# An attention and Fourier-mixing block: turns as transposes of paired tiles, and four changes of order and engine beside them

### What is the reference?

```python
def attention(x, w_qkv, w_o):                    # per image: n = 1024 tokens, c = 192
    q, k, v = split_heads(x.reshape(8, n, c) @ w_qkv)          # 12 heads, hd = 16
    attn = softmax(einsum('bhqd,bhkd->bhqk', q, k) * hd ** -0.5)
    out = einsum('bhqk,bhkd->bhqd', attn, v)
    return merge_heads(out) @ w_o

def mixer(x, w1, b1, w2, b2, bias_w, bias_b):    # 4 blocks of 48 channels
    bias = x @ bias_w.T + bias_b
    xr, xi = rfftn(x, axes=(1, 2))               # 32 x 17 frequencies
    r1, i1 = relu(complex_block_mul(xr, xi, w1) + b1)
    r2 = r1 @ w2[0] - i1 @ w2[1] + b2[0]
    i2 = r2 @ w2[1] + i1 @ w2[0] + b2[1]
    return irfftn(complex(r2, i2)) + bias

x = x + attention(group_norm(x))
x = x + mixer(group_norm(x))
```

### What was edited?

- `turn` makes four transposes of 128 x 128 (two token tiles side by side) in place of eight matmuls with 64 columns of weights. For this the token tiles lie in pairs (t, t + 4) in `x_in` and `x1`: `place` says where, and an image is loaded by two transfers.
- In a step, each score tile of the first half goes ahead of its max tile and each of the second half behind it; the turn of the maxima (and `split_shift` on VectorE) moves from the step's end to behind the weighted sum, and its entry in the ring with it.
- In the body, `normalise` goes from VectorE to GpSimd. In prologue and tail it stays on VectorE.
- In the prologue, `groups` moves up to `ident` among the constants and both are loaded first; the weights are loaded without waiting for the image, the rest of the constants behind them; the 18 copies that arrange `w_qk` go from GpSimd to ScalarE, behind the third turn; the matmuls that keep TensorE busy all read `inv_all`.

```diff
@@ ring_order
         out += pieces_at(u, START) + [("max", u, 0), ("max", u, 1)]
-        out += pieces_at(u, MID) + [("max", u, 2), ("max", u, 3)]
         if u in SHIFT_AT:
             out.append(("turned", u))
+        out += pieces_at(u, MID) + [("max", u, 2), ("max", u, 3)]
@@ build
+        def place(t):
+            half, n = divmod(t, NT // 2)
+            return 2 * n + half
+        def follow_at(b, u, prep, post):
+            return ([(0, b + 1, *what) for what in PREP_FOLLOW.get(u, []) if prep]
+                    + [(1, b - 1, *what) for what in POST_FOLLOW.get(u, []) if post])
+        def load_image(eng, b):
+            for half in range(2):
+                t = slice(NT // 2 * half, NT // 2 * (half + 1))
+                eng.dma_start(x_in[:, half::2, :], image(x, b)[:, t, :]).then_inc(x_loaded, 16)
@@ sync, prologue
-                at, n = where["ident"]
-                sp.dma_start(cst[:, at:at + n], consts[:, at:at + n]).then_inc(constants_loaded, 16)
-                sp.dma_start(x_in[:, :, :], image(x, 0)).then_inc(x_loaded, 16)
+                n = sum(where["groups"])
+                sp.dma_start(cst[:, 0:n], consts[:, 0:n]).then_inc(constants_loaded, 16)
+                load_image(sp, 0)
...
-                sp.wait_ge(x_loaded, 16)
                 for rows in halves_of:
                     sp.dma_start(w_raw[rows, :, :], w_rows[:, :, 0:2 * C]).then_inc(weights_loaded, 16)
-                sp.dma_start(cst[:, n:n_const], consts[:, n:n_const]).then_inc(constants_loaded, 16)
                 for rows in halves_of:
                     sp.dma_start(wv[rows, :, :], w_rows[:, :, 2 * C:3 * C]).then_inc(weights_loaded, 16)
+                sp.dma_start(cst[:, n:n_const], consts[:, n:n_const]).then_inc(constants_loaded, 16)
                 load_x(1)
@@ gpsimd
+            def normalise(which, b, k):
+                what = (xt, xt1)[which]
+                pool.wait_ge(calc_done[which], CALCS * (b + 1))
+                nc.gpsimd.tensor_scalar(what[:, k, :], what[:, k, :], calc[:, which, 8, 0:1],
+                                        calc[:, which, 9, 0:1], ALU.mult,
+                                        ALU.subtract).then_inc(normed[which], 1)
...
+                    for which, image_no, kind, k in follow_at(b, u, prep, post):
+                        if kind == "normalise":
+                            normalise(which, image_no, k)
@@ scalar (the same copies leave gpsimd's prologue)
+            def arrange_weights():
+                act.wait_ge(weights_loaded, 16 * 4)
+                for c in range(THIRDS):
+                    for group in range(2 * NG):
+                        src = w_raw[:, c, 64 * group:64 * (group + 1)]
+                        nc.scalar.copy(
+                            w_qk[:, c, 64 * group:64 * (group + 1)].rearrange("p (r d h) -> p r d h", r=2, h=2),
+                            src.rearrange("p (h r d) -> p r d h", h=2, r=2)).then_inc(qk_weights, 1)
...
                     prep_piece(0, kind, k, early_bank(no))
+                    if (kind, k) == ("turn", 2):
+                        arrange_weights()
@@ vector, body
                     for tile in tiles[:2]:
                         take_max(*tile)
+                    if u in shift_steps(prep):
+                        split_shift(*next_half(b, u), turned_in(b, u))
...
                     for tile in tiles[2:]:
                         take_max(*tile)
-                    if u in shift_steps(prep):
-                        split_shift(*next_half(b, u), turned_in(b, u))
@@ tensor
             def turn(bank_, src, third):
                 for t in range(NT // 2):
-                    for half in range(2):
-                        last = mm(bank_[ROWS * half:ROWS * (half + 1), P * t:P * (t + 1)],
-                                  src[:, t + NT // 2 * half, third::THIRDS], ident,
-                                  start=True, stop=True)
+                    both = src[:, 2 * t:2 * t + 2, :].rearrange("p t n -> p (t n)")
+                    last = nc.tensor.transpose(bank_[:, P * t:P * (t + 1)], both[:, third::THIRDS], ident)
                 return last
@@ tensor, body
                     pieces(u, START)
+                    score_tile(b, g, s, 0)
                     for tile in tiles[0:1]:
                         max_tile(b, u, *tile)
-                    score_tile(b, g, s, 0)
+                    score_tile(b, g, s, 1)
                     for tile in tiles[1:2]:
                         max_tile(b, u, *tile)
-                    score_tile(b, g, s, 1)
...
+                    if u in shift_steps(prep):
+                        turn_shift(b, u, *next_half(b, u))
                     pieces(u, MID)
-                    score_tile(b, g, s, 2)
                     for tile in tiles[2:3]:
                         max_tile(b, u, *tile)
-                    score_tile(b, g, s, 3)
+                    score_tile(b, g, s, 2)
                     for tile in tiles[3:]:
                         max_tile(b, u, *tile)
-                    if u in shift_steps(prep):
-                        turn_shift(b, u, *next_half(b, u))
+                    score_tile(b, g, s, 3)
```

More of the change, by code:

```diff
@@ L248, in constants @@
     sign[BS:CH] = -1
-    parts = {"ident": np.eye(P), "fw": fw, "iw": iw, "fh": fh.reshape(P, P) / SIDE,
+    parts = {"ident": np.eye(P), "groups": groups, "fw": fw, "iw": iw, "fh": fh.reshape(P, P) / SIDE,
              "fh7": fh7.reshape(P, C) / SIDE, "ih": ih.reshape(P, P), "ih7a": ih7a.reshape(P, P),
-             "ih7b": ih7b, "groups": groups, "sign": sign}
+             "ih7b": ih7b, "sign": sign}
     where, at = {}, 0
@@ L563, in normalise_tokens @@
             t = slice(4 * half, 4 * half + 4)
+            kept = slice(half, NT, 2)
             if n == 0:
@@ L568, in normalise_tokens @@
             if n in (0, 2):
-                ops.tensor_tensor(tok_n[:, t, :], x1[:, t, :],
+                ops.tensor_tensor(tok_n[:, t, :], x1[:, kept, :],
                                   affine[:, 0:1, :].broadcast_to([P, 4, C]),
@@ L577, in normalise_tokens @@
             if n in (4, 5):
-                ops.tensor_tensor(x1[:, t, :], x1[:, t, :],
+                ops.tensor_tensor(x1[:, kept, :], x1[:, kept, :],
                                   bias_all[:, :].unsqueeze(1).broadcast_to([P, 4, C]),
@@ L649, in load_x @@
                 after(sp, prep_made, N_PREP * (b - 1) + PREP_NO["turn", 2] + 1)
-                sp.dma_start(x_in[:, :, :], image(x, b)).then_inc(x_loaded, 16)
+                load_image(sp, b)
             def load_residual(b):
@@ L893, in prologue @@
                 nc.gpsimd.memset(v_aug[:, :, :, :, HD:HD + 1], 1.0).then_inc(cleared, 1)
[L894 to L900, removed]
                 for kind, k in PREP:
@@ L1119, in post_piece @@
                         post_taken(dve, b - 1, "idftw", 3)
-                    nc.vector.tensor_tensor(x1[:, t, :], bank_[:, 0:C], x_res[:, t, :],
+                    nc.vector.tensor_tensor(x1[:, place(t), :], bank_[:, 0:C], x_res[:, t, :],
                                             ALU.add).then_inc(done, 1)
@@ L1124, in post_piece @@
                     dve.wait_ge(tokens_done, TOKEN_OPS * b + 5 + k % 2)
-                    nc.vector.tensor_tensor(x1[:, t, :], bank_[:, 0:C], x1[:, t, :],
+                    nc.vector.tensor_tensor(x1[:, place(t), :], bank_[:, 0:C], x1[:, place(t), :],
                                             ALU.add).then_inc(done, 1)
@@ L1133, in post_piece @@
                                             bank_[:, 0:2 * C].rearrange("p (t n) -> p t n", t=2),
-                                            x1[:, 2 * k:2 * k + 2, :],
+                                            x1[:, place(2 * k):place(2 * k) + 3:2, :],
                                             ALU.add).then_inc(done, 1)
@@ L1163, in signs @@
                 dve.wait_ge(mixer_loaded, MIXER_LOADS)
+                dve.wait_ge(constants_loaded, 32)
                 sign = const("sign", CH)
@@ L1201, in body @@
                         take_max(*tile)
-                    if u in shift_steps(prep):
-                        split_shift(*next_half(b, u), turned_in(b, u))
                     if first and u == SIGNS_AT:
                         signs()
[L1206 to L1211, removed]
+                    for which, image_no, kind, k in follow_at(b, u, prep, post):
+                        if kind != "normalise":
+                            follow(which, image_no, kind, k)
                     if not (first and g == 0):
@@ L1391, in prep_piece @@
                     if k == 0:
-                        pe.wait_ge(x_loaded, 16 * (b + 1))
+                        pe.wait_ge(x_loaded, 32 * (b + 1))
                     last = turn(bank_, x_in, k)
@@ L1512, in prologue @@
                         prep_taken(pe, 0, *PREP[no - EARLY_BANKS])
-                    if kind == "mean":
-                        pe.wait_ge(constants_loaded, 32)
```

(7 more changed lines are left out.)

### What does the profiler show before the change?

The page is one execution under the profiler, slowest core; times in us unless marked ns, Lnnn a source line. Parts: engine busy times, 40 slices in busy tenths (PEclk is TensorE's granted clock), DMA queues, the critical chain, the costliest instruction groups (busy, mean ns, idle before and its releaser), DMA issues.

```text
span 1466.2 us, 27125 instructions
## 1 busy us (share of the span) xinstructions
PE 1402.4 (96%) x9852; PEld 668.4 (46%) x9852; DVE 1153.8 (79%) x2123; ACT 1010.8 (69%) x2018; POOL 187.9 (13%) x277
## 2 busy tenths in 40 slices
PE   7899989999999999999999999999999999999977
PEld 4434333444444444444545454444445454434454
DVE  4788888997799878987799878988799878988041
ACT  1166777777767777777777777677777777677712
POOL 2000000040011200140001300140010400040000
PEclk8699999999999999999999999999999999999999
DMA  6610321233530533323422524324432424311323
GB/s 127 88 25 11 79 73 34 52 91 67 109 84 22 106 85 75 74 73 76 104 74 45 107 68 88 80 58 78 109 71 43 87 74 85 88 33 44 82 44 89
DMA packets 100605, 106.35 MB, mean 73 GB/s; under 512 B 24760, under 2 KB 77560, under 8 KB 100472
## 3 DMA queue, kind: packets, MB, share of 16 engines
q1 hardware_dynamic: 98584, 102.98, 32.6%
q10 hardware_dynamic: 1888, 1.63, 0.6%
HBM read 26.99 MB, written 6.67 MB: 23 GB/s over the span
## 4 chain that ended last, share of the span: by engine, by line
PE 81%; DVE 10%; issue 2%; ACT 2%; DMA 1%; POOL 1%; ACTq 0%; SPq 0%; DVEq 0%; POOLq 0%
PE o_acc L1317 23%; PE ring L1293 16%; PE scores L1255 15%; PE ring L1340 10%; DVE row_max L1053 8%; PE ring L1329 3%; PE ring L1451 2%; PE ring L1444 2%; PE ring L1438 2%; PE ring L1357 2%; PE ring L1430 2%; PE ring L1457 1%; DVE qk_parts L1106 1%; ACT probs L941 1%; PE scores L1340 1%
## 5 line engine op out<-in xcount | busy, mean ns | idle before, releaser
L1053 DVE TENSOR_REDUCE row_max<-ring 128x1 f32<-128x512 f32 x1536 | 973.4, 682 | 173.1 <-PE ring L1293 166.9
L941 ACT ACTIVATE probs<-scores 128x512 f32<-128x512 f32 x1536 | 830.0, 599 | 253.9 <-PE scores L1255 252.4
L1293 PE MATMUL ring<-k_stack,q_stack 48*128 48x512 f32 x1536 | 597.3, 465 | 27.8 <-DVE row_max L1053 17.1
L1255 PE MATMUL scores<-q_stack,k_stack 50*128 50x512 f32 x1536 | 598.3, 462 | 1.3 <-ACT probs L941 1.2
L1317 PE MATMUL o_acc<-probs,v_aug 128*18 128x512 f32 x3072 | 406.2, 601 | 4.7 <-ACT o_raw L949 3.6
L1255 PEld LDWEIGHTS scores<-q_stack,k_stack 50*128 50x128 f32 x1536 | 244.3, 185 | 312.6 <-ACT probs L941 298.2
L1293 PEld LDWEIGHTS ring<-k_stack,q_stack 48*128 48x128 f32 x1536 | 248.3, 187 | 153.3 <-DVE row_max L1053 103.9
L584 POOL TENSOR_TENSOR inv_all<-o_raw,inv_all 128x1024 f32<-128x1024 f32 x23 | 54.5, 2371 | 565.0 <-DMA inv_all<-inv_rows 565.0
L1317 PEld LDWEIGHTS o_acc<-probs,v_aug 128*18 128x18 f32 x3072 | 52.0, 96 | 124.1 <-issue 83.8
L1340 PE MATMUL ring<-xt,w_qk 64*128 64x256 f32 x540 | 69.2, 385 | 0.8 <-DVE xt L1092 0.8
L1340 PEld LDWEIGHTS ring<-xt,w_qk 64*128 64x128 f32 x540 | 54.2, 189 | 11.8 <-DVE row_max L1053 3.8
(11 more groups left out here) (159 smaller groups left out, 1020.2 us busy)
## 6 DMA issues: line engine op xcount, KB each, us to landing
k_stack<-qk_parts SPq DMA_DIRECT2D x144, 128.0 KB, 4.4
q_stack<-qk_parts SPq DMA_DIRECT2D x285, 64.0 KB, 2.2
inv_all<-inv_rows SPq DMA_DIRECT2D x23, 512.0 KB
rows_b<-rows_a SPq DMA_DIRECT2D x122, 96.0 KB, 3.0
x_in<-in_x_dram SPq DMA_DIRECT2D x8, 768.0 KB, 5.3
x_res<-in_x_dram SPq DMA_DIRECT2D x8, 768.0 KB, 5.3
spec_b<-spec_a SPq DMA_DIRECT2D x60, 102.0 KB, 2.3
o_t<-inv_all SPq DMA_DIRECT2D x184, 32.0 KB, 2.3
```

Of the source, the lines that this page charges most:

```text
L941: nc.scalar.activation(probs[:, GH * (s % 2) + h, :], scores[:, n % SCORE_BANKS, :], ACT.Exp, scale=SCALE).then_inc(probs_made, 1)
L1053: nc.vector.tensor_reduce(row_max[:, which, m:m + 1], max_bank(b, g, unit, i), AX.X, ALU.max).then_inc(max_taken, 1)
L1255: mm(scores[:, n % SCORE_BANKS, :], k_stack[rows, 2 * g + hp, P * kt:P * (kt + 1)], q_stack[rows, g, half, hp, :], start=True, stop=True). ...
L1293: mm(max_bank(b, g, unit, i), q_stack[rows, g, half, hp, P * qt:P * (qt + 1)], k_stack[rows, 2 * g + hp, HALF * which:HALF * (which + 1)], ...
```

### How fast was the old version?

| what | value |
|---|---|
| time, median of 3 runs | 1471.29 us (1470.57 to 1473.84) |
| profiled execution: time, span | 1468.0 us, 1466.2 us |
| busy: TensorE | 1402.4 us (96%) |
| busy: VectorE | 1153.8 us (79%) |
| busy: ScalarE | 1010.8 us (69%) |
| busy: GpSimd | 187.9 us (13%) |
| of VectorE: row maxima | 973.4 us, 1536 of 682 ns |
| of VectorE: normalising `xt`, `xt1` | 24.9 us, 48 of 538 ns |
| chain that ended last | TensorE 81%, VectorE 10%, ScalarE 2% |

### What did the forecast say?

The prediction took TensorE to bound the body. It summed 14 us (body turns), 2 (normalising), 5 (prologue) and 2 (prologue and tail turns) to 23 us saved, so 1448 us, range 1432 to 1462.

### Faster or slower?

Faster: a run takes 1.1% less time than it did.

The changed kernel took 1454.73 us (median of 4 runs, 1451.65 to 1456.01) beside 1470.93 us before: a ratio of 0.9885, 95% interval 0.9865 to 0.9905. Measured once more beside the experiments it took 1450.76 us (6 runs) beside 1470.62, a ratio of 0.986 (0.9832 to 0.9888). So it is 16 to 20 us faster; the forecast was 23 us.

What follows compares the result with a forecast made beforehand.

Steps and rivals of the forecast that it cites:

- TensorE sets the pace in the body: Body: TensorE, busy 169.13 of 170 us in a middle stretch, bounds it, so TensorE time removed mostly shortens the step.
- A turn falls from 1.06 us to about 0.64, and a fifth of that is lost to VectorE: Body turns: each saves about 0.42 us; VectorE, nearly as loaded in steps with statistics, keeps a fifth: 18 us becomes 14.
- the sum's two terms: Body: shorter turns were to give 14 us and normalising on GpSimd 2 us, added as separate gains.
- Turns: 14 us in the body and 2 in prologue and tail: Forty-two body turns were to give 14 us after VectorE's share, and six turns in prologue and tail 2 us.
- Normalising on GpSimd gives 2 us: Body: the move takes most of 24.9 us off VectorE, whose maxima sometimes hold the ring; gain 2 us.
- The prologue gives 5 us of 7: Prologue: waits for constants and behind weight copies go, about 7 us; later stacking transfers may keep 2, leaving 5 us.
- The order of score and max tiles is neutral: Steps: score before max, and shift's turn behind the weighted sum, were to neither gain nor cost time.
- The 0.1 us of waiting in each of 384 steps: Strongest way to slower: early score tiles wait for ScalarE, delaying max tiles; 38 us, ending at 1486 us; slower overall 0.06.

### Why was the prediction right, and which term was too large?

The kernel became faster, 1470.93 to 1454.73 us, because TensorE is the bound in the body and each of the 48 turns (three for each of the two normalisations of an image, from tokens x channels to channels x tokens) got shorter. The new turns alone, put into the kernel before, took it from 1473.72 to 1463.85 us; the old turns put back into the changed kernel cost 12 to 15 us (against its two measurements, at 0.9885 and 0.986 of the kernel before). The second cause is the prologue: the old one put back alone cost 5.4 to 9.1 us. The forecast was 1448 us, in a range of 1432 to 1462.

- *TensorE sets the pace in the body.* Right. It stayed busy for 167.4 of 170 us after the change, and with the old turns put back a steady body grew by 2.07 us, at the steps that hold turns.
- *A turn falls from 1.06 us to about 0.64, and a fifth of that is lost to VectorE.* Right in the steady bodies of the changed kernel: a turn takes 0.65 us, and 2.07 of 2.46 us an image show when the old turns are put back. With the new turns alone in the kernel before, only 1.2 us an image show: VectorE, which still normalises there, becomes the bound in step 16 of a body, which took 5.48 us in place of 4.83. So the fifth holds only together with the move of the normalising to GpSimd, and the sum's two terms are not independent. The mechanism is the single pass: a float32 transpose is one instruction on TensorE where a plain matmul is two, and the same paired tiles as plain matmuls took 1.59 us a turn and 1496.4 us in all.
- *Turns: 14 us in the body and 2 in prologue and tail.* This is the mis-sized term, and it failed at the two ends. With the old turns put back, images 1 to 7 took 13.3 us more in the profiles, as much as the sum has for the 39 turns there; all changes together made these bodies 12.5 us shorter, where the sum has about 15 with the normalising. But image 0's body became 2.9 us longer and the tail (from the last step's first score tile to the end) 2.1 us longer, where the sum has each about 1 us shorter; the tail did so though its three turns are 1.4 us shorter. The sum took the granted clock as unchanged. In the profiles the steady bodies ran at 2.4 GHz throughout, but the clock of image 0's body was 0.91 on average where it had been 0.96, and that of the tail 0.94 where it had been 1.00. That the clock is what costs time there is shown by busy matmuls in TensorE's waits (in prologue and tail, and one in the setup of image 0's body), with the same short turns: in the one profile of it the clock was 0.95 and 1.00, the body took 160.1 us (in two profiles of the changed kernel 164.6 and 163.4) and the tail 80.4 (82.4 and 82.9).
- *What a us at the lower clock costs.* In the kernel before, 40 runs spread from 1465 to 1477 us, and time follows the time at 1.2 GHz (41 to 71 us of a run) with a correlation of 0.94, 0.38 us for each us. This holds among runs of one kernel and doesn't price a difference between two: with more busy matmuls in prologue and tail alone the time at 1.2 GHz fell from 53.6 to 64.0 us to 37.7, which would be 6 to 10 us, and the kernel gained 0.7 to 4.4 us.
- *Why the clock falls more at the ends is not settled.* The short turns have a part in it: on one chip 12 runs with the old turns in the changed kernel had 38 to 59 us at 1.2 GHz, and 18 runs of kernels with the new ones 52 to 79; the new turns alone in the kernel before had a median of 70.2 us where it had 58.9. But the dip in image 0's body was there with the old turns too, 20.5 us long. Old turns in prologue, image 0's body and tail alone brought 49.5 us at 1.2 GHz and no change in time, and the one profile had stretches at 1.2 GHz in the tail all the same, which took 84.4 us. Either the transposes count for less, or the waits between short pieces grow. The Trainium skill, in "TensorE: Matmul & The Clock Gate", Part 4 (PE-mode transpose), states that a transpose doesn't count as TensorE being busy as a matmul does. No run here shows that: transposes at the ends made twice over, to the old turns' length, gave 58.2 us with runs too far apart to tell, and plain matmuls in place of all transposes, longer than either form, still had 55.3 us.
- *Normalising on GpSimd gives 2 us.* Near in size, but as the difference of two larger amounts. Put back on VectorE it cost 1 to 5 us by the medians, with intervals that overlap no difference; the profiles show what these hide. Step 16 of each body of images 1 to 6 took 4.87 us with normalising on GpSimd and 5.45 with it on VectorE, 3.5 us in all: the maxima did hold TensorE. GpSimd had room on average, but a piece takes 2085 ns there where VectorE took 538, and three of them delay the tokens that TensorE needs in step 27; this cost 0.6 to 2.7 us a run. The forecast didn't name that cost.
- *The prologue gives 5 us of 7.* Slightly low: q and k started 6.25 us earlier, the first score tile 6.3, and the stacking transfers kept none of it. The old prologue put back alone cost 5.4 to 9.1 us.
- *The order of score and max tiles is neutral.* Held: the old order of these tiles and of the turn of the maxima, put back, cost 1 to 5 us against the two measurements of the changed kernel, within the uncertainty, and the steady body as a whole didn't change but for a step that varies by itself. The 0.1 us of waiting in each of 384 steps that would have made the change slower didn't come.

A version better than both came from the same reading: with busy matmuls in more of TensorE's waits in prologue and tail and one in the setup of image 0's body, the time at 1.2 GHz was 23.1 us and the kernel took 1443.94 us, beside 1450.76 for the changed kernel and 1470.62 before.

### What carries over to other kernels?

Where TensorE bounds a stage, a float32 turn is cheaper as transposes than as matmuls by an identity, and what it saves can be read from the start-to-start distances of the timeline. A sum of saved TensorE time needs a line for the granted clock in the stages where TensorE also waits: here image 0's body and the tail became longer though their turns became shorter. Where time is taken off one engine, look for the step in which the next one becomes the bound, and look at single steps, body by body: they showed 0.6 us an image that medians of six runs could not. Before a difference of a few us is explained, compare the time at the lower clock, run by run.

### What did the runs show of the hardware that was not expected?

- Of a plain float32 matmul, 128 weight columns in place of 64 are no bargain when only 128 columns move: 0.20 us an instruction (8 in 1.59 us) against 0.066 us (16 in 1.06 us), with weight loads of 267 and 169 ns. Half as many instructions took one and a half times as long.
- GpSimd needed 2085 ns for a `tensor_scalar` of 128 x 512 with two per-partition operands, and VectorE 538. The Trainium skill, in "GPSIMD Engine Reference", section 4.1 (Engine selection), calls one-input operations there about as fast as the line rate; here, with one input tile, GpSimd took 3.9 times as long as VectorE, and the measurement decides.
- Runs of one kernel on one core spread over 12 us in 1471, and the clock goes with nearly all of it: the 40 runs of the kernel before had 41 to 71 us at 1.2 GHz and lie close to a line of 0.38 us for each us.
